# Two graph layers on one core: norms moved to ACT, a sum read from PSUM, rows summed by PE, running sums stored by SyncE

## The chip, the cores and the metric

The kernel runs on one core of a Trainium2 chip, as one program. The metric is the device time of one execution in microseconds; the time before is the median of three runs. An execution was also taken by the hardware profiler, and all rows below come from it. Engines: PE (TensorE, matrix products; its weight loads are listed as PEld), DVE (VectorE), ACT (ScalarE), POOL (GpSimd, which here issues the indirect DMAs), SP (SyncE, which issues all plain DMAs). Sixteen DMA engines move the data between HBM and SBUF.

## What is computed

There are 50,000 nodes with 128 features and 50,000 edges sorted by their destination. A three-layer graph network is added to x, then a two-layer graph attention:

```python
h = relu(layernorm(x))
def sage_gcn(h, W, b):
    agg = segment_sum(h[src], dst, N)
    return ((agg + h) * inv[:, None]) @ W + b          # inv = 1 / (degree + 1)
h = sage_gcn(h, W0, b0); h = relu(layernorm(h, g0, be0))
h = sage_gcn(h, W1, b1); h = relu(layernorm(h, g1, be1))
x = x + sage_gcn(h, W2, b2)
h = relu(layernorm(x))
# twice: q, k, v from h; e = edge features @ We
#   alpha = q[dst] . (k[src] + e) / sqrt(32), softmax over the edges of one dst
#   h = segment_sum(attn * (v[src] + e), dst) + h @ Wskip + bskip
return x + h
```

All is f32. Products by W0, W1 and W2 are made before the sums over edges, so that only 128-wide rows are gathered.

## The kernel before

Edges are laid out 392 to each of the 128 partitions, in order of their destination. A unit is 7 edges of every partition (`J = 7`, `UW = 896` columns, 448 KB); there are `NU = 56` units. The program is a row of stages (functions `..._phase`), parted by barriers of all engines, and every stage but the small ones is a loop over the 56 units, written once for each engine; an engine runs its own list in the order it is written, and semaphores alone tie the lists together. There is no scheduler.

A gathering stage works so. POOL issues seven indirect DMAs a unit (one per edge column, 128 rows of 512 B each) into a ring `R` of eight units. DVE adds up rows of the same destination along a partition: seven `scalar_tensor_tensor` (the scan: row = previous row x `cont` + row), so that the last edge of a destination holds its sum. A product by `lastf` (or `last_inv`) keeps the last ones only, and a second sum adds the node's own row `L`. What follows depends on the stage:

- `sage_phase`, layers 1 and 2: squares (ACT), reduction to the variance (DVE), square root (ACT), inverse and normalisation (DVE), transposes (PE), `relu` with the affine part (ACT), product by w (PE), copy out (ACT). Layer 1 also makes the edge embeddings (angles on DVE, sine on ACT, transposes and products on PE). Layer 2 also makes `t2x`: ACT scales each PSUM row by `inv_e` into the tile `O2`, and DVE adds x (`V`) to it (line 1033).
- `resid_phase`: mean (reduce, line 1434, and subtraction, 1438), squares on ACT, inverse, normalisation and relu in one operation on DVE (1443), then the products for queries and skip.
- `score_phase` and `softmax_phase`: untouched.
- `weighted_phase` runs twice, for the first convolution with `mid` true and for the second with `mid` false. The second multiplies the value rows by the attention, scans them, adds the skip product plus x (`L`, from PSUM, line 1912), keeps the last rows (1931), adds `L` (1933), and POOL writes the rows of every node to the output by an indirect DMA (line 1842).

A destination whose edges run over the end of a partition is put right by a small stage after each loop (`layer_fix_phase`, `resid_fix_phase`, `conv_fix_phase`). It needs the running sum at the first end of a segment in each partition. For this POOL issues a capture after every four units: an indirect DMA of half the ring `R` (14 KB a partition), whose index lets through only those partitions whose segment ends in that chunk, into the table `cap` (`cap0` in layer 1). A gather into a slot waits for the capture of the chunk that held it, and for DVE to be past it. The fix-up stage fetches the row from `cap` by `head_i`.

SP's list is in order too: loads three units ahead, stores as the results come, each behind its semaphore.

## Time and profile before

| | |
|---|---|
| median of three runs | 4759.38 us (4758.93 to 4766.97) |
| the profiled execution | 4758.77 us, span 4757.0 us |
| busy: PE, DVE, ACT, POOL | 3149.1, 3589.0, 1878.5, 2921.4 us |
| granted TensorE clock, mean | 0.751 |
| DMA | 995.91 MB, mean 209 GB/s |

The stages, in us from the start of the span: indexing 1 to 251, first stage 253 to 795, layer 1 799 to 1418, layer 2 1439.8 to 2007, residual 2028.0 to 2645, scores 2667 to 3193, softmax to 3260, weighted sums 3265 to 3549, scores 3566 to 4086, softmax to 4153, scatter stage (weighted sums of the second convolution) 4157 to 4733.6; the small fix-up stages lie between. "Busy" is the time in which an engine worked on instructions; the time in which POOL's own code issues a DMA beside the instruction's recorded duration counts as idle "issue". A granted clock of 0.5 is 1.2 GHz, one of 1.0 is 2.4 GHz.

### The profile page before, as it was taken

How to read it: one execution, taken by the hardware profiler on the slowest of the kernel's cores; microseconds unless marked ns; L12 is line 12 of the kernel's file. 1: busy time of each engine (PE TensorE's matmuls, PEld its weight loads, DVE VectorE, ACT ScalarE, POOL GpSimd, SP SyncE). 2: the span in 40 equal slices, each digit the busy share in tenths (PEclk: the TensorE clock that was granted, in tenths of full speed). 3: DMA queues.
4: the chain of work that ended last, by engine and by line, in shares of the span. 5: the costliest groups of instructions: out<-in, count | busy, mean ns of one | idle time of the engine just before them, and what ended most of it. 6: DMA issues, size and time to landing. Idle time of an engine off the chain costs nothing. (4 is left out here: it accounts for less than half of the span.)

```text
span 4757.0 us, 50740 instructions
## 1 busy us (share of the span) xinstructions
PE 3149.1 (66%) x13592; PEld 2114.4 (44%) x13592; DVE 3589.0 (75%) x7067; ACT 1878.5 (39%) x5113; POOL 2921.4 (61%) x2869
## 2 busy tenths in 40 slices
PE   7157775777773666548777688864777788376552
PEld 2035554566652444424444344443554444254441
DVE  9768886999966888767777366678975767787763
ACT  8147775889873555534444111102431111011110
POOL 0067775766637777577777477750007777177776
PEclk9579998899995555667777677777987877665655
DMA  5057776777755777667777476655976766265552
GB/s 161 24 179 248 257 254 196 224 246 255 248 194 165 235 240 237 217 205 268 260 267 258 158 206 204 196 155 215 374 290 188 208 203 203 84 229 186 185 181 71
DMA packets 542994, 995.91 MB, mean 209 GB/s; under 512 B 148463, under 2 KB 302903, under 8 KB 541902
## 3 DMA queue, kind: packets, MB, share of 16 engines
q1 hardware_dynamic: 443734, 805.40, 51.1%
q0 software_dynamic: 98976, 187.28, 13.7%
q8 instruction: 110, 1.80, 0.2%
q14 instruction: 174, 1.43, 0.1%
HBM read 544.99 MB, written 585.83 MB: 238 GB/s over the span
## 5 line engine op out<-in xcount | busy, mean ns | idle before, releaser
L1782 PE MATMUL psB<-w,hsT 128*128 128x256 f32 x1568 | 564.9, 486 | 0.0
L1842 POOL DMA_INDIRECT out<-C,node_i x392 | 421.7, 1076 | 224.0 <-issue 117.3
L1717 DVE TENSOR_TENSOR KV<-psB,E 128x512 f32<-128x512 f32 x448 | 277.7, 621 | 322.3 <-PE psB L1782 321.8
L1364 POOL DMA_INDIRECT R<-t,gl_i x392 | 434.5, 1108 | 123.0 <-issue 116.7
L679 POOL DMA_INDIRECT R<-in_x,xidx_i x392 | 397.7, 1014 | 148.0 <-issue 119.3
L927 POOL DMA_INDIRECT R<-t,src_i x392 | 387.2, 988 | 148.2 <-issue 115.2
L1757 ACT ACTIVATE hsT<-psA 128x512 f32<-128x512 f32 x224 | 114.9, 542 | 918.1 <-PE psA L1768 916.1
L927 POOL DMA_INDIRECT R<-t,gl_i x392 | 399.9, 1020 | 122.8 <-issue 117.1
L1651 POOL DMA_INDIRECT H<-hx,gl_i x392 | 384.1, 980 | 119.6 <-issue 118.4
L1651 POOL DMA_INDIRECT H<-c,gl_i x392 | 383.7, 979 | 119.5 <-issue 119.5
L1167 PE MATMUL psA<-ident,X 128*128 128x128 f32 x784 | 165.4, 374 | 406.3 <-DVE X L1048 277.9
L1782 PEld LDWEIGHTS psB<-w,hsT 128*128 128x128 f32 x1568 | 319.8, 230 | 146.7 <-issue 82.0
L1010 DVE SCALAR_TENSOR_TENSOR R<-R,cont 128x128 f32<-128x128 f32 x782 | 276.5, 354 | 120.9 <-DMA R<-t,gl_i 85.2
L1975 ACT ACTIVATE hT<-psA 128x512 f32<-128x512 f32 x224 | 114.7, 542 | 592.9 <-PE psA L2004 590.8
L2017 PE MATMUL psB<-w,hT 128*128 128x128 f32 x1568 | 327.3, 368 | 0.0
L1167 PEld LDWEIGHTS psA<-ident,X 128*128 128x128 f32 x784 | 125.7, 192 | 435.7 <-DVE X L1048 292.5
L1180 PE MATMUL psB<-w,hT 128*128 128x128 f32 x1568 | 312.5, 356 | 0.1
L1526 PE MATMUL psB<-w,hT 128*128 128x256 f32 x784 | 311.2, 528 | 0.0
L2017 PEld LDWEIGHTS psB<-w,hT 128*128 128x128 f32 x1568 | 273.6, 261 | 63.7 <-issue 53.0
L1768 PE MATMUL psA<-ident,H 128*128 128x128 f32 x784 | 147.7, 346 | 223.6 <-DMA H<-hx,gl_i 113.1
L1180 PEld LDWEIGHTS psB<-w,hT 128*128 128x128 f32 x1568 | 261.1, 250 | 63.0 <-issue 62.6
L1921 DVE SCALAR_TENSOR_TENSOR R<-R,cont 128x128 f32<-128x128 f32 x782 | 275.5, 352 | 17.9
(402 smaller groups left out, 7625.9 us busy)
## 6 DMA issues: line engine op xcount, KB each, us to landing
t<-O SPq DMA_DIRECT2D x112, 448.0 KB
edge_emb<-E SPq DMA_DIRECT2D x112, 448.0 KB, 4.7
E<-edge_emb SPq DMA_DIRECT2D x112, 448.0 KB, 5.2
vj<-KV SPq DMA_DIRECT2D x112, 448.0 KB, 6.0
V<-vj SPq DMA_DIRECT2D x112, 448.0 KB, 6.5
t<-O SPq DMA_DIRECT2D x56, 462.0 KB
xe<-R SPq DMA_DIRECT2D x56, 448.0 KB
t0e<-O SPq DMA_DIRECT2D x56, 448.0 KB, 3.5
```

Source lines behind the costliest of these rows:

```text
L679: nc.gpsimd.indirect_dma_start(R[:, u % ring, j, :], None, x[:, :], bass.IndirectOffsetOnAxis(st.xidx_i[:, t:t + 1], 0)).then_inc(rows_in[ ...
L927: nc.gpsimd.indirect_dma_start(R[:, u % RING, j, :], None, table[:, :], bass.IndirectOffsetOnAxis(index[:, t:t + 1], 0)).then_inc(rows_in[ ...
L1010: own.mark(nc.vector.scalar_tensor_tensor(row, before, st.cont[:, t:t + 1], row, ALU.mult, ALU.add))
L1167: ins = nc.tensor.transpose(psA[:, 2 * (u % slots) + h, j * P:(j + 1) * P], X[:, u % NB, (lo + j) * P:(lo + j + 1) * P], st.ident[:, :])
L1180: ins = nc.tensor.matmul(bank[:, j * P:(j + 1) * P], hT[:, u % 2, (lo + j) * P:(lo + j + 1) * P], st.w[layer][:, :], start=False, stop=(j ...
L1364: nc.gpsimd.indirect_dma_start(R[:, u % RING, j, :], None, st.t2[:, :], bass.IndirectOffsetOnAxis(st.gl_i[:, t:t + 1], 0)).then_inc(rows_i ...
L1526: ins = nc.tensor.matmul(bank[:, j * 2 * P:(j + 1) * 2 * P], hT[:, u % 2, (lo + j) * P:(lo + j + 1) * P], st.w4[:, 0, 2 * P:4 * P], start= ...
L1651: nc.gpsimd.indirect_dma_start(H[:, v % KB, j, :], None, table[:, :], bass.IndirectOffsetOnAxis(st.gl_i[:, t:t + 1], 0)).then_inc(rows_in[ ...
L1717: nc.vector.tensor_tensor(KV[:, v % VB, lo:lo + n, :, :], psB[:, b, 0:n * 2 * P].rearrange("p (j c d) -> p j c d", c=2, d=P), E[:, v % QB, ...
L1782: ins = nc.tensor.matmul(bank[:, j * 2 * P:(j + 1) * 2 * P], hsT[:, v % 2, (lo + j) * P:(lo + j + 1) * P], st.w4[:, conv, 0:2 * P], start= ...
L1842: nc.gpsimd.indirect_dma_start(out[:, :], bass.IndirectOffsetOnAxis(st.node_i[:, t:t + 1], 0), C[:, u % OB, j * P:(j + 1) * P], None, boun ...
L2017: ins = nc.tensor.matmul(bank[:, j * P:(j + 1) * P], hT[:, u % 2, (lo + j) * P:(lo + j + 1) * P], weights, start=False, stop=(j == n - 1))
```

## The change

Five edits, in four stages:

1. In layers 1 and 2, the residual stage and the scatter stage the captures go. SP stores the running sums of every unit (`R`) to a table `sums` (`keep_sums`), and a gather into a slot waits for the store of the unit that held it. The fix-up stages fetch their row from `sums` by `fix_self`. `cap0` is gone; `cap` is still used by the first weighted sums. The ring keeps its eight units (`GB = 8`).
2. Layer 2: ACT normalises (seven products of 128 columns by a scale per row); DVE's inverse goes to the front of its iteration. ACT scales the product rows by `inv_e` in place in PSUM, and DVE adds x reading PSUM, in two halves, right after the scan of a unit; PE's next products wait for these sums (`tx`) and not for ACT's scaling.
3. Residual stage: `bn_stats` on DVE for mean and variance, seven a unit, and small operations on their halves; ACT normalises, subtracts the mean and takes the relu in one operation per row. The squares on ACT are gone.
4. Layer 1: the order of ACT's square root and sine alternates from unit to unit.
5. The second call of `weighted_phase` is a function of its own, `scatter_phase`: ACT scales the last sums into `RL`, PE adds them to the skip product by a product with the identity, and DVE makes the output row with one sum from PSUM, two units later than the scan.

```diff
             for u in range(NU):
-                if u >= RING:
-                    if u % CHUNK == 0:
-                        pool.wait_ge(*captured(u // CHUNK - 2))
-                    pool.wait_ge(s["xe"], u - RING + 2)
-                if u >= RING - 1 and u % CHUNK == CHUNK - 1:
-                    capture(u // CHUNK - 1)
+                if u >= GB:
+                    pool.wait_ge(kept[u % GB], 16 * (u // GB))
+                    pool.wait_ge(s["xe"], u - GB + 2)
                 pool.sem_inc(s["fence"], 1)
...
+            def keep_sums(u):
+                sp.wait_ge(s["xe"], u + 1)
+                sp.dma_start(edge_unit(st.sums, u).rearrange("p (j d) -> p j d", d=P), R[:, u % GB, :, 0:P]
+                             ).then_inc(kept[u % GB], 16)
...
+                if 1 <= k <= NU:
+                    keep_sums(k - 1)
...
             def with_x(u):
-                dve.wait_ge(s["o2"], 2 * u + 2)
                 dve.wait_ge(x_in[u % VB], 16 * (u // VB + 1))
-                nc.vector.tensor_tensor(O2[:, u % OB, :], O2[:, u % OB, :], V[:, u % VB, :], ALU.add
-                                        ).then_inc(s["tx"], 1)
+                if u >= OB:
+                    dve.wait_ge(stx[u % OB], 16 * (u // OB))
+                for h, (lo, n) in enumerate(HALVES):
+                    part = slice(lo * P, (lo + n) * P)
+                    dve.wait_ge(s["o2"], 2 * u + h + 1)
+                    nc.vector.tensor_tensor(O2[:, u % OB, part], psB[:, 2 * (u % slots) + h, 0:n * P],
+                                            V[:, u % VB, part], ALU.add).then_inc(s["tx"], 1)
...
             for k in range(NU + 6):
+                if not embed and 2 <= k < NU + 2:
+                    inverse(k - 2)
                 if k < NU:
                     sums(k)
+                if not embed and k >= 6:
+                    with_x(k - 6)
...
+            def normalise(u):
+                act.wait_ge(s["rs"], u + 1)
+                act.wait_ge(s["sq"], u + 1)
+                for j in range(J):
+                    x = X[:, u % NB, j * P:(j + 1) * P]
+                    ins = act.activation(x, x, ACT.Copy, scale=rs[:, u % 2, j:j + 1])
+                ins.then_inc(s["nm"], 1)
...
+                act.wait_ge(s["o"], 2 * u + 2)
                 for h, (lo, n) in enumerate(HALVES):
                     for j in range(n):
                         t = u * J + lo + j
-                        ins = act.activation(O2[:, u % OB, (lo + j) * P:(lo + j + 1) * P],
-                                             psB[:, 2 * (u % slots) + h, j * P:(j + 1) * P], ACT.Copy,
-                                             scale=st.inv_e[:, t:t + 1])
+                        y = psB[:, 2 * (u % slots) + h, j * P:(j + 1) * P]
+                        ins = act.activation(y, y, ACT.Copy, scale=st.inv_e[:, t:t + 1])
...
                 if 1 <= k <= NU:
-                    deviation(k - 1)
-                    if embed:
+                    if not embed:
+                        deviation(k - 1)
+                    elif k % 2:
+                        deviation(k - 1)
                         encode(k - 1)
+                    else:
+                        encode(k - 1)
+                        deviation(k - 1)
...
-                        pe.wait_ge(s["o" if embed else "o2"], 2 * (u - slots) + h + 1)
+                        pe.wait_ge(s["o" if embed else "tx"], 2 * (u - slots) + h + 1)
...
-                own.link(nc.vector.tensor_reduce(total[:, u % 2, :], a, AX.X, ALU.add))
-                if u >= CB:
-                    dve.wait_ge(sc[u % CB], 16 * (u // CB))
-                    dve.wait_ge(s["tp"], 2 * (u - CB) + 2)
-                nc.vector.scalar_tensor_tensor(wide(C[:, u % CB, :]), per_row(total[:, u % 2, :]), -1.0 / P, a,
-                                               ALU.mult, ALU.add).then_inc(s["mean"], 1)
...
-                nc.vector.scalar_tensor_tensor(c, c, 0.0, per_row(rs[:, u % 2, :]), ALU.max, ALU.mult
-                                               ).then_inc(s["nm"], 1)
+                for j in range(J):
+                    own.mark(nc.vector.bn_stats(stats[:, j, :], a[:, j, :]))
...
+                for j in range(J):
+                    ins = act.activation(C[:, u % CB, j * P:(j + 1) * P], A[:, u % AB, j * P:(j + 1) * P], ACT.Relu,
+                                         scale=rs[:, u % 2, j:j + 1], bias=shift[:, u % 2, j:j + 1])
+                ins.then_inc(s["nm"], 1)
```

The core of the new `scatter_phase` (DVE, ACT, PE; its POOL list is the one of before without captures, and SP stores the sums as above, four units late):

```diff
+            def rows(u):
+                dve.wait_ge(x_in[u % XB], 16 * (u // XB + 1))
+                if u >= OB:
+                    dve.wait_ge(scat[u % OB].sem, gone[u % OB] + 16 * J * (u // OB))
+                for h, (lo, n) in enumerate(HALVES):
+                    dve.wait_ge(s["y"], 2 * u + h + 1)
+                    part = slice(lo * P, (lo + n) * P)
+                    ins = nc.vector.tensor_tensor(C[:, u % OB, part], psB[:, 2 * (u % 2) + h, 0:n * P],
+                                                  X1[:, u % XB, part], ALU.add)
...
+            for k in range(NU + 2):
+                if k < NU:
+                    sums(k)
+                if k >= 2:
+                    rows(k - 2)
...
+                for j in range(J):
+                    t = u * J + j
+                    ins = act.activation(RL[:, u % 2, j * P:(j + 1) * P], R[:, u % GB, j, :], ACT.Copy,
+                                         scale=st.lastf[:, t:t + 1])
...
+                    if u >= 2:
+                        pe.wait_ge(s["c"], u - 1)
...
+                    pe.wait_ge(s["rl"], u + 1)
+                    nc.tensor.matmul(bank[:, 0:n * P], st.ident[:, :], RL[:, u % 2, lo * P:(lo + n) * P],
+                                     start=False, stop=True).then_inc(s["y"], 1)
```

On DVE in the residual stage, one unit of before, from one scan to the next (`total` is the mean's sum, `rs` the inverse deviation of the unit two back):

```order
L1427 SCALAR_TENSOR_TENSOR R<-R,cont 128x128 [waits phase_sem19,phase_sem15,phase_sem1,rows_in3,phase_sem6]
L1427 SCALAR_TENSOR_TENSOR R<-R,cont 128x128 [waits phase_sem1] x6
L1430 TENSOR_TENSOR A<-R,last_inv 128x896 [waits phase_sem1]
L1432 TENSOR_TENSOR A<-A,L 128x896 [waits phase_sem1]
L1434 TENSOR_REDUCE total<-A 128x7 [waits phase_sem2]
L1438 SCALAR_TENSOR_TENSOR C<-total,A 128x896 [waits phase_sem7,phase_sem23,phase_sem1]
L1453 RECIPROCAL rs<-sd 128x7 [waits phase_sem5,phase_sem3]
L1443 SCALAR_TENSOR_TENSOR C<-C,rs 128x896 [waits phase_sem1]
```

and now:

```order
L1436 SCALAR_TENSOR_TENSOR R<-R,cont 128x128 [waits phase_sem1] x6
L1439 TENSOR_TENSOR A<-R,last_inv 128x896 [waits phase_sem1]
L1441 TENSOR_TENSOR A<-A,L 128x896 [waits phase_sem1]
L1444 BN_STATS stats<-A 128x6 [waits phase_sem2]
L1444 BN_STATS stats<-A 128x6 x6
L1450 TENSOR_TENSOR apart<-stats 128x7 [waits phase_sem1]
L1451 TENSOR_TENSOR total<-stats 128x7
L1452 TENSOR_TENSOR both<-stats 128x7
L1453 SCALAR_TENSOR_TENSOR apart<-apart 128x7 [waits phase_sem1]
L1457 TENSOR_TENSOR ve<-both,apart 128x7 [waits phase_sem4,phase_sem1]
L1463 RECIPROCAL rs<-sd 128x7 [waits phase_sem6,phase_sem4]
L1464 SCALAR_TENSOR_TENSOR shift<-total,rs 128x7 [waits phase_sem1]
```

Four operations over 896 columns remain as two; the reduction, the subtraction and the normalisation are gone, and seven `BN_STATS` and six small operations on seven columns stand in their place.

On PE in the scatter stage, one unit's products of before (`hT` are the transposed rows of the skip product):

```order
L2014 MATMUL psB<-bias,ones 128x512 [waits phase_sem7]
L2017 MATMUL psB<-w,hT 128x128 [waits phase_sem5]
L2017 MATMUL psB<-w,hT 128x128 x3
L2014 MATMUL psB<-bias,ones 128x384 [waits phase_sem7]
L2017 MATMUL psB<-w,hT 128x128 [waits phase_sem5]
L2017 MATMUL psB<-w,hT 128x128 x2
```

and now:

```order
L2139 MATMUL psB<-bias,ones 128x512 [waits phase_sem5]
L2143 MATMUL psB<-w,hT 128x128 [waits phase_sem7]
L2143 MATMUL psB<-w,hT 128x128 x3
L2146 MATMUL psB<-RL,ident 128x512 [waits phase_sem4]
L2139 MATMUL psB<-bias,ones 128x384 [waits phase_sem5]
L2143 MATMUL psB<-w,hT 128x128 [waits phase_sem7]
L2143 MATMUL psB<-w,hT 128x128 x2
L2146 MATMUL psB<-RL,ident 128x384 [waits phase_sem4]
```

The bank of a half is closed by a product with the identity, which waits for ACT's scaled sums (`rl`), and is opened only after DVE has made the row of two units before (`c`).

On ACT in layer 2, one iteration of before:

```order
L1091 ACTIVATE hT<-psA,gb 128x512 [waits phase_sem9,phase_sem7]
L1091 ACTIVATE hT<-psA,gb 128x384 [waits phase_sem9,phase_sem7]
L1100 ACTIVATE O<-psB 128x512 [waits phase_sem9,phase_sem26]
L1100 ACTIVATE O<-psB 128x384 [waits phase_sem9]
L1109 ACTIVATE O_4<-psB,inv_e 128x128 [waits phase_sem30]
L1109 ACTIVATE O_4<-psB,inv_e 128x128 x6
L1078 ACTIVATE SQ<-X 128x896 [waits phase_sem4,phase_sem2]
L1084 ACTIVATE sd<-ve 128x7 [waits phase_sem6,phase_sem4]
```

and now:

```order
L1102 ACTIVATE hT<-psA,gb 128x512 [waits phase_sem10,phase_sem8]
L1102 ACTIVATE hT<-psA,gb 128x384 [waits phase_sem10,phase_sem8]
L1111 ACTIVATE O<-psB 128x512 [waits phase_sem10,phase_sem37]
L1111 ACTIVATE O<-psB 128x384 [waits phase_sem10]
L1121 ACTIVATE psB<-psB,inv_e 128x128 [waits phase_sem11]
L1121 ACTIVATE psB<-psB,inv_e 128x128 x6
L1094 ACTIVATE X<-X,rs 128x128 [waits phase_sem3,phase_sem6]
L1094 ACTIVATE X<-X,rs 128x128 x6
L1081 ACTIVATE SQ<-X 128x896 [waits phase_sem4,phase_sem2]
L1087 ACTIVATE sd<-ve 128x7 [waits phase_sem6,phase_sem4]
```

The normalisation of the unit two back stands between the scaling and the squares of the new unit, and the scaling waits for the copies of its own unit (`phase_sem11`).

## Rows read from the trace of the kernel before

**Rows 1.** Busy time by stretch: layers 1, 2, residual, scores, weighted sums, scatter.

```profile
core 0: us, PE busy (x) PEld busy (x) DVE busy (x) ACT busy (x) POOL busy (x), PEclk, DMA share, GB/s
799.00:1418.00 619.00, 447.64 (x2464) 352.64 (x2464) 536.84 (x1064) 513.72 (x839) 401.33 (x406) 0.91 0.72 230
1439.00:2008.00 569.00, 334.05 (x1288) 249.60 (x1288) 456.70 (x784) 283.70 (x728) 414.96 (x406) 0.57 0.72 227
2028.00:2646.00 618.00, 450.79 (x1400) 254.92 (x1400) 455.12 (x728) 277.95 (x1176) 454.18 (x406) 0.72 0.73 250
2667.00:3194.00 527.00, 416.59 (x1400) 242.54 (x1400) 348.21 (x784) 57.54 (x112) 385.07 (x393) 0.78 0.66 196
3265.00:3550.00 285.00, 221.78 (x1288) 168.33 (x1288) 271.87 (x840) 116.33 (x224) 13.91 (x14) 0.88 0.96 360
4157.00:4734.00 577.00, 319.80 (x1288) 240.21 (x1288) 394.01 (x672) 59.07 (x112) 435.42 (x406) 0.58 0.55 179
```

**Rows 2.** Groups by line on POOL: gathers, scatter writes, captures.

```profile
L1364 POOL DMA_INDIRECT R<-t,gl_i x392 | 434.5, 1108 | 123.0 <-issue 116.7 <-POOLq L67 3.8 <-DVE A L1432 2.1
L1842 POOL DMA_INDIRECT out<-C,node_i x392 | 421.7, 1076 | 224.0 <-issue 117.3 <-DVE C L1933 106.5 <-DMA out<-C,node_i 0.3
L927 POOL DMA_INDIRECT R<-t,gl_i x392 | 399.9, 1020 | 122.8 <-issue 117.1 <-POOLq L67 3.6 <-DVE X L1016 1.5
...
L912 POOL DMA_INDIRECT cap<-R,cap_i x28 | 29.2, 1042 | 74.1 <-issue 44.4 <-DVE X L1016 29.7
L1349 POOL DMA_INDIRECT cap<-R,cap_i x14 | 19.6, 1403 | 12.2 <-DVE A L1432 8.3 <-issue 4.0
```

**Rows 3.** Timeline, residual stage, one unit (start, length, engine, line).

```profile
2320.10 1.09 DVE L1430 TENSOR_TENSOR A<-R,last_inv 128x896 f32<-128x896 f32 x1
2320.16 1.85 POOL L1364 DMA_INDIRECT R<-t,gl_i  x1 [0.30 <-issue]
2321.23 1.09 DVE L1432 TENSOR_TENSOR A<-A,L 128x896 f32<-128x896 f32 x1
2322.32 0.94 POOL L1364 DMA_INDIRECT R<-t,gl_i  x1 [0.30 <-issue]
```

**Rows 4.** Timeline, scatter stage: writes beside a PSUM sum and a scan.

```profile
4197.34 1.28 DVE L1912 TENSOR_TENSOR L<-psB,L 128x512 f32<-128x512 f32 x2
4197.47 0.98 POOL L1842 DMA_INDIRECT out<-C,node_i  x1 [0.30 <-issue]
...
4198.66 0.35 DVE L1921 SCALAR_TENSOR_TENSOR R<-R,cont 128x128 f32<-128x128 f32 x1
4198.76 1.11 POOL L1842 DMA_INDIRECT out<-C,node_i  x1 [0.30 <-issue]
```

**Rows 5.** Groups by line on DVE and ACT, whole program.

```profile
L1427 DVE SCALAR_TENSOR_TENSOR R<-R,cont 128x128 f32<-128x128 f32 x391 | 138.0, 353 | 130.2 <-DMA R<-t,gl_i 117.7
L1466 ACT ACTIVATE SQ<-C 128x128 f32<-128x128 f32 x392 | 115.5, 296 | 331.7 <-DVE C L1438 331.7
```

**Rows 6.** Timeline, fix-up stage: a reduction of one 128-wide row.

```profile
2017.60 0.29 DVE L1279 TENSOR_REDUCE ve<-SQ 128x1 f32<-128x128 f32 x1
```

**Rows 7.** Timeline: last gather of layer 2; last gather and last ACT work of the residual.

```profile
1975.08 1.82 POOL L927 DMA_INDIRECT R<-t,gl_i  x1 [0.30 <-issue]
...
2603.25 1.06 POOL L1364 DMA_INDIRECT R<-t,gl_i  x1 [0.30 <-issue]
...
2644.76 0.38 ACT L1490 ACTIVATE O<-psB 128x256 f32<-128x256 f32 x1 [0.24 <-PE psB L1526]
```

**Rows 8.** Groups by line on DVE and PE, scatter stretch 4157 to 4734.

```profile
L2017 PE MATMUL psB<-w,hT 128*128 128x128 f32 x784 | 192.7, 418 | 0.0
...
L1931 DVE TENSOR_TENSOR C<-R,lastf 128x896 f32<-128x896 f32 x56 | 61.2, 1093 | 52.4 <-DMA out<-C,node_i 51.2
```

**Rows 9.** Groups by line on ACT and DVE, layer 1, 799 to 1418.

```profile
L1118 ACT ACT_TABLE_LOAD x56 | 71.8, 1283 | 1.0
...
L998 DVE CAST gl_i<-R 128x7 int32<-128x7 f32 x56 | 9.9, 177 | 29.9 <-DMA R<-t,src_i 28.1
```

479 lines of the change are left out of this document (274 added, 205 removed).

## The prediction

> **What bounds the kernel now.** I read the views in this order: busy time by stretch, the POOL groups, the timeline of one unit, then the waits of the single lines. The chain of waits on the page ends inside the last fix-up stage and says nothing of the rest, because barriers part the stages; so each stage is read by itself.
>
> The stretches [rows 1] show POOL busy for 415 us of 569 in layer 2, 454 of 618 in the residual stage and 435 of 577 in the scatter stage. That looks like slack, but between two indirect DMAs POOL always needs another 0.30 us of issue (117 us over 384 gaps, [rows 2]). In layer 2: 392 gathers x 1.020 + 392 x 0.305 + 13 captures x (1.04 + 0.30) = 400 + 120 + 17 = 537 us. The last gather starts at 1975.1 and lasts 1.8 [rows 7], that is 537 us after 1439.8: POOL never stood still. The residual stage gives 434.5 + 120 + 13 x (1.40 + 0.30) = 577, and the last gather ends at 2604.3 [rows 7], 576 after 2028.0. In the scatter stage 435 + 123 leaves 18 us of the 577, all ahead of the first write. So three stages are bound by the rate at which POOL issues. DVE in them waits for landings: 118 us before the first scan [rows 5], 51 before L1931 [rows 8].
>
> Why does a gather last 1.02 us in one stage and 1.11 in another? The timeline [rows 3] tells: one that starts 0.06 us into a 1.09 us sum of two SBUF tiles lasts 1.85 us, which is what is left of the DVE operation (1.03) and 0.82 more; the next, which starts beside none, lasts 0.94. In the scatter stage a write that starts 0.13 us into a sum whose first input is PSUM lasts 0.98, and one that starts inside a scan (two SBUF inputs, 0.35 us) lasts 1.11 [rows 4]. So the floor is 0.94 + 0.31 = 1.25 us per gather and 0.98 + 0.305 = 1.285 per scatter write; what lies above is time blocked by DVE operations with two SBUF inputs: 392 x 0.08 = 31 us in layer 2, 392 x 0.168 = 66 in the residual stage, 392 x 0.096 = 38 in the scatter stage [rows 2].
>
> The Trainium skill, page "SBUF — State Buffer", section "Who interferes with whom", says that a VectorE instruction with two SBUF inputs blocks a GpSimd one that reads SBUF, and one with at most one does not. By that rule the trace agrees. The same page, section "SBUF: two separate sides", has a warning that lays starved descriptors to VectorE's 2-port perf modes; read alone, the sums here would block nothing and taking them away would free nothing, and the time would be that of rival 1. The trace speaks against it: the blocked gather stands beside a sum of two tiles.
>
> Layer 1 is different: DVE is busy for 537 us of 619 [rows 1], waits 28 for its first rows [rows 9], and the 1,064 gaps between its instructions and the drain of the pipeline are the rest. It is DVE's own.
>
> **The change part by part**, against the profiled execution (4758.77 us, span 4757.0).
>
> *Captures gone.* POOL loses 13 captures ahead of the last gather: 17 us in layer 2, 22 in the residual stage, 13 x 1.285 = 17 in the scatter stage. In layer 1 they lie beside DVE and give nothing. Their replacement is 56 stores of 448 KB on SyncE in each of four stages, so the cost moves to the DMA engines. The stretch of the weighted sums [rows 1] moves four such tables in 0.96 x 285 = 274 us of all engines: 68 us for one. New DMA work: layer 2 0.72 x 569 + 68 = 478, scatter 0.55 x 577 + 68 = 385: hidden under POOL. Residual: 0.73 x 618 + 68 = 519, or 9.27 us a unit, against a POOL period of 9.1 (below): the store is the next bound there. In layer 1 the rows are cut out of 132-wide ones, so packets are of 512 B. No row shows such a store alone; the score stage (one gather, two loads, one store in such packets) uses 0.66 x 527 = 348 us, and layer 2 says 410 - 4 x 68 = 138 for a gather, so 348 - 138 - 136 = 74. Below, 68 (as the wide form); above, 136 (as much as a gather). I take 74: 446 + 74 = 520 of 619, hidden; with 136 it is 582, still less than 619.
>
> *Layer 2, the norm on ACT.* DVE loses L1048 and its two-SBUF sum L1033 becomes two sums that read PSUM; wide operations that block POOL go from four to two per unit. The pair that stays (L1014, L1016) follows itself directly, so I leave two thirds of the 31 us: 20 (bounds 0 and 31). POOL: 392 x 1.25 + 20 = 510 instead of 537: -27. ACT gets seven products of 128 columns at 0.296 [rows 5], 2.1 us on top of 283.7/56 = 5.1: 7.2 of a 9.1 us unit, hidden while gathers run. In the drain, when ACT works without pause, it isn't: two units x 2.1 us, plus the wait of the in-place scaling for the copies before it (5 x 0.3) and one later start: +6. Layer 2: -21.
>
> *Residual.* DVE loses L1434, L1438 and L1443 (three of 1.09) and gets seven BN_STATS of 128 columns, five small operations and one more in the inverse. BN_STATS is in no row: below, 0.18 (a seven-wide cast, [rows 9]), above, 0.353 (a scan, [rows 5]); I take the 128-wide reduction, 0.29 [rows 6], so 2.0 us. A unit of DVE: scans 2.5, two wide 2.2, BN_STATS 2.0, seven small 1.3, gaps 0.3 = 8.3, or 8.8 at the upper bound; below 9.27, hidden. POOL is left with the same wide pair as layer 2, so the same 20 us: 490 + 20 = 510. The DMA engines want 519. Last gather at 519 instead of 576: -57. The tail (2604.3 to 2645.1, [rows 7], PE and ACT in turns) stays, with +2 for the two norms in it. -55.
>
> *Scatter.* DVE loses L1931 and L1933; of three wide blocking operations one stays, so 38 us become 13. ACT scales the sums (7 x 0.296), hidden at 59 us of 577. PE gets two identity products over as many columns as its seven products by w, 192.7/56 = 3.4 us a unit [rows 8]: 5.7 + 3.4 = 9.1 at the granted 0.58. The same plain work takes 221.8/56 = 4.0 at 0.88 [rows 1]. I price it at nothing: four C buffers stand between PE and POOL, and the period is 9.1 to 9.2. It is the thinnest cover here. The first write needs three units of scans and the cold products, about 17 us as now. 17 + 392 x 1.285 + 13 = 534 instead of 575: -41.
>
> *Layer 1* keeps its DVE order. ACT loads 56 tables fewer (1.28 each, [rows 9]) but is not waited for: 0, with -5 to +20. The smaller zero stores, the extra semaphores and the fix-ups that read the new table: 0.
>
> Sum: -21 - 55 - 41 = -117, so 4642 for that execution. It lies 0.6 us under the median of the three runs (4759.38); I predict 4642.
>
> **The rivals.**
>
> 1. *The long gathers are not cured.* POOL may meet the remaining DVE operation as often as it met the one removed, since both run in step with landings. For it: a few places in the unit hold most long gathers. Against: those that begin beside one-SBUF operations are at the floor [rows 4]. Then layer 2 keeps 31, the residual 66 (490 + 66 = 556 for 519) and the scatter 38: +11 + 37 + 25 gives 4715.
>
> 2. *The DMA engines.* If packets take 20% longer with five more tables in flight, the residual stage needs 519 x 1.2 = 623 for 562 in all, and layer 1 624 plus what it lacks at its ends, some 15 over now: 4642 + 61 + 15 = 4718. Against: the weighted sums run at 0.96 and 360 GB/s [rows 1], the residual stage would need (250 x 618 + 25,700)/562 = 321.
>
> 3. *Better still.* POOL meets nearly none of the remaining operations, and DMA packets overlap: 20 and 13 us go, the residual's last gather is at 495 rather than 519: 4585.
>
> 4. *PE bounds the scatter stage.* At the low clock a unit of 9.1 us plus waits for C of 1 us: 56 x 10.1 + 17 = 583, +49: 4691.
>
> 5. *Slower.* BN_STATS makes DVE the bound of the residual stage. It has 6.3 us of other work a unit, so it decides from (9.27 - 6.3)/7 = 0.42 us each. At 0.75, twice and a half the 128-wide reduction, the unit is 11.6 us, the stage 56 x 11.6 + 43 = 693: 4642 + 131 = 4773. Against: nothing 128 wide on DVE takes over 0.36.
>
> **How the numbers follow.** Forecast 0.58; rival 1 0.13; rival 2 0.10; rival 3 0.09; rival 4 0.06; rival 5 0.04. The range 4585 to 4716 reaches to rivals 1 and 3 where they come in full and leaves out their far ends, half of rival 2 and rival 5: under 2 in 10. The forecast's own range is 4615 to 4675. Faster by over 0.2% (about what a measurement of this kernel can tell from no change) takes all but rival 5 and the far end of rival 2: 0.94; within 0.2% 0.02; slower 0.04.
>
> **What would show it.** In the profile after: POOL's gathers near 0.99 us in layer 2 and the residual, scatter writes near 1.01; no capture; last gather of each 510 to 520 us from its start; layer 1 within 5 us of 619; DMA share of the residual above 0.90; the tail of layer 2 at 36 us. BN_STATS over 0.42, gathers still at 1.1, DVE idle over 100 us for landings in the residual, or PE without idle time in the scatter stage would each prove a step wrong.

## The result and the profile after

The changed kernel takes 4638.38 us (median of 4 runs, 4624.47 to 4648.92); the kernel before, in the same series, 4759.16. The ratio is 0.9741, 95% interval 0.9714 to 0.9767: 2.6% faster, 4 us below the 4642 forecast. The profiled execution took 4645.16 us, its span is 4643.4.

The stages, from the first to the last instruction of each, in the two profiled executions:

| stage | before | after | change | forecast | same code in other kernels below |
|---|---|---|---|---|---|
| first (not touched) | 541.2 | 535.6 | -5.6 | | 534.1 to 549.9 |
| layer 1 | 618.6 | 618.5 | -0.1 | 0 | 616.8 to 618.7 |
| layer 2 | 567.4 | 556.1 | -11.3 | -21 | 551.1 to 556.1 |
| residual | 617.1 | 551.6 | -65.5 | -55 | 543.0 to 554.7 |
| both score stages (not touched) | 1045.9 | 1051.0 | +5.1 | | |
| scatter | 575.9 | 541.5 | -34.4 | -41 | 537.0 to 541.5 |

The last column matters: it holds the same stage in all profiled kernels whose code for it is the same, and the stage moves by 5 to 16 us between them, except layer 1. So the misses of 10, 10 and 7 us are read with that beside them. Against the means of those kernels, the changed one included (553.8, 548.3 and 538.8), the changes are -14, -69 and -37; of the kernel before there is one profile only.

Busy time by stretch (columns as in [rows 1]), of the kernel after: layer 1, layer 2, residual, scatter.

```profile
794.00:1413.00 619.00, 469.62 (x2464) 355.00 (x2464) 536.64 (x1064) 443.16 (x784) 389.49 (x392) 0.89 0.87 270
1435.00:1992.00 557.00, 309.72 (x1288) 241.49 (x1288) 397.57 (x784) 401.95 (x1120) 397.04 (x392) 0.63 0.82 277
2012.00:2564.00 552.00, 419.35 (x1400) 244.54 (x1400) 395.56 (x1288) 313.96 (x784) 395.10 (x392) 0.75 0.89 325
4079.00:4621.00 542.00, 338.13 (x1512) 211.98 (x1512) 271.26 (x560) 168.75 (x504) 406.11 (x392) 0.82 0.69 236
```

Beside [rows 1]: POOL has 392 operations where it had 406; DVE loses 59 us in layer 2, 59 in the residual and 123 in the scatter; ACT gains 118, 36 and 110. The DMA share rises everywhere. In the scatter stage the mean granted PE clock went from 0.58 to 0.82 of 2.4 GHz, so PE now spends more of the stage at the upper of its two levels (2.4 GHz, against 1.2). Its busy time hardly grew (320 to 338), although it has the identity products besides. That these products are what holds the clock up fits, but no run takes them away alone.

The groups of POOL, kernel after (scatter writes; gathers of layer 2, the residual and layer 1), beside [rows 2]:

```profile
L2018 POOL DMA_INDIRECT out<-C,node_i x392 | 406.1, 1036 | 223.0 <-issue 114.2 <-DVE C L2082 108.4 <-DMA out<-C,node_i 0.3
L912 POOL DMA_INDIRECT R<-t,gl_i x392 | 397.0, 1013 | 122.8 <-issue 119.2 <-POOLq L68 3.7
L1367 POOL DMA_INDIRECT R<-t,gl_i x392 | 395.1, 1008 | 123.0 <-issue 119.2 <-POOLq L68 3.8
...
L912 POOL DMA_INDIRECT R<-t,src_i x392 | 389.5, 994 | 157.1 <-issue 121.1 <-POOLq L68 29.1 <-DVE X L1007 3.5
```

In the residual the mean gather fell from 1108 to 1008 ns, which alone is 39 us; with the 22 of the captures that is the move of its last gather from 576 to 514 us after the stage's start. In layer 2 it fell only from 1020 to 1013.

### The profile page after: what moved, and what is told of

Read it like the earlier page. It is cut to its first block and busy times, and to the rows that moved or that the text cites. A ratio compares the mean times of both kernels' runs of the same rounds, so it can differ in the third digit from the quotient of the medians.

```text
span 4643.4 us, 52239 instructions
## 1 busy us (share of the span) xinstructions
PE 3135.1 (68%) x13816; PEld 2068.1 (45%) x13816; DVE 3349.2 (72%) x7515; ACT 2070.0 (45%) x5449; POOL 2804.8 (60%) x2813
## 5 line engine op out<-in xcount | busy, mean ns | idle before, releaser
L2018 POOL DMA_INDIRECT out<-C,node_i x392 | 406.1, 1036 | 223.0 <-issue 114.2
L912 POOL DMA_INDIRECT R<-t,src_i x392 | 389.5, 994 | 157.1 <-issue 121.1
L912 POOL DMA_INDIRECT R<-t,gl_i x392 | 397.0, 1013 | 122.8 <-issue 119.2
L1367 POOL DMA_INDIRECT R<-t,gl_i x392 | 395.1, 1008 | 123.0 <-issue 119.2
L1001 DVE SCALAR_TENSOR_TENSOR R<-R,cont 128x128 f32<-128x128 f32 x782 | 276.3, 353 | 141.2 <-DMA R<-t,gl_i 108.5
L1197 PE MATMUL psB<-w,hT 128*128 128x128 f32 x1568 | 314.7, 358 | 7.8 <-ACT hT L1102 7.8
L1197 PEld LDWEIGHTS psB<-w,hT 128*128 128x128 f32 x1568 | 261.9, 251 | 70.9 <-issue 58.1
L1184 PE MATMUL psA<-ident,X 128*128 128x128 f32 x784 | 137.6, 327 | 199.8 <-ACT hT L1102 106.2
L849 PE MATMUL psB<-w,hT 128*128 128x128 f32 x1568 | 241.5, 296 | 0.0
L1719 DVE COPY_PREDICATED Q<-goes_on_i,Q 128x128 f32<-128x128 int32 x782 | 234.7, 300 | 8.4 <-issue 0.2
L1786 PEld LDWEIGHTS psA<-ident,H 128*128 128x128 f32 x784 | 122.4, 182 | 253.2 <-DMA H<-hx,gl_i 124.3
L1221 PE MATMUL psB<-we,eaT 128*128 128x256 f32 x784 | 231.2, 444 | 3.2 <-ACT eaT L1136 1.6
L2082 DVE TENSOR_TENSOR C<-psB,X 128x512 f32<-128x512 f32 x112 | 70.0, 625 | 220.3 <-DMA out<-C,node_i 203.1
```

The costliest lines, as they stand in the source:

```text
L849: ins = nc.tensor.matmul(bank[:, j * P:(j + 1) * P], hT[:, i % 2, (lo + j) * P:(lo + j + 1) * P], st.w[0][:, :], start=False, stop=(j == n ...
L912: nc.gpsimd.indirect_dma_start(R[:, u % GB, j, :], None, table[:, :], bass.IndirectOffsetOnAxis(index[:, t:t + 1], 0)).then_inc(rows_in[u ...
L1001: own.mark(nc.vector.scalar_tensor_tensor(row, before, st.cont[:, t:t + 1], row, ALU.mult, ALU.add))
L1197: ins = nc.tensor.matmul(bank[:, j * P:(j + 1) * P], hT[:, u % 2, (lo + j) * P:(lo + j + 1) * P], st.w[layer][:, :], start=False, stop=(j ...
L1367: nc.gpsimd.indirect_dma_start(R[:, u % GB, j, :], None, st.t2[:, :], bass.IndirectOffsetOnAxis(st.gl_i[:, t:t + 1], 0)).then_inc(rows_in[ ...
L1786: ins = nc.tensor.transpose(psA[:, 2 * (v % 2) + h, j * P:(j + 1) * P], H[:, v % KB, lo + j, :], st.ident[:, :])
```

## What was open after the result

Three stages still run at POOL's rate (floor 0.94 + 0.31 us per gather, 0.98 + 0.31 per scatter write), and what lies above the floor is 28 us in layer 2, 26 in the residual and 21 in the scatter. Theory A, the prediction's: each VectorE operation with two SBUF operands blocks a gather that starts inside it, so each one removed gives its share. Theory B: how many gathers meet an operation is set by where it falls in the unit, because VectorE starts on landings and so runs in step with the gathers; removing or moving one shifts all others. Rivals to both: DMA engines at a share of 0.89, or VectorE's busy time as such.

To count, each gather is booked under the VectorE operation that is in progress 0.1 us after it starts, over all 392 gathers of a stage in the trace.

## Captures for stores, alone

```
- capture(u // CHUNK - 1)      # POOL, indirect, every 4 units
+ keep_sums(k - 1)             # SyncE, every unit, in layers 1, 2, residual, scatter
```
(in the kernel before; all else of it stays)

> The kernel before with one edit alone: captures go, SyncE stores the running sums (layers 1 and 2, residual, scatter). Issue theory: only the captures' own time on GpSimd leaves, 17 us in layer 2, 22 in the residual, 17 in the scatter, 0 in layer 1 (its stage ends with VectorE): about 4703 us, ratio 0.988, stages 550, 595 and 559; the mean gather stays near 1.06 us in layer 2 and 1.12 in the residual. Rival (the DMA engines bind): the stores take back what the captures give, ratio 0.995 or more.

4709.13 us, ratio 0.9887 (0.9861 to 0.9913). Stages: layer 1 619.7, layer 2 557.4 (-10), residual 594.9 (-22), scatter 559.8 (-16). The issue theory held in the residual and the scatter and gave 10 of its 17 us in layer 2; the rival (ratio 0.995 or more) is out. Layer 2 and the residual of this kernel:

```profile
1439.00:1997.00 558.00, 331.41 (x1288) 248.06 (x1288) 456.19 (x784) 283.80 (x728) 405.41 (x392) 0.57 0.85 276
2018.00:2613.00 595.00, 450.39 (x1400) 252.53 (x1400) 455.02 (x728) 277.72 (x1176) 439.48 (x392) 0.72 0.85 301
```

Its two POOL groups, residual and layer 2:

```profile
L1341 POOL DMA_INDIRECT R<-t,gl_i x392 | 439.6, 1121 | 123.0 <-issue 119.1 <-POOLq L67 3.9
L913 POOL DMA_INDIRECT R<-t,gl_i x392 | 405.4, 1034 | 122.9 <-issue 119.2 <-POOLq L67 3.7
```

Two things follow. The price of the captures, 22 and 17, came out to 1 us in the residual and the scatter, but in the residual 5 of the 22 are a shorter tail (40.8 to 36.1 us) and the mean gather rose from 1108 to 1121. In layer 2, 17 us of captures went and 10 came, because the mean gather rose from 1020 to 1034: the gathers that take the captures' places meet something. And layer 2 is at 557.4 here with the norm and the sum with x still on VectorE, against 556.1 in the changed kernel (553.8 in the mean of its code): the other two edits of layer 2 seem to have brought 1 to 4 us. In the residual they brought 43: of its gathers in this kernel, 54, about one per unit, are booked to the old mean subtraction (L1420) and last 1.78 us on average; (1.78 - 0.94) x 54 = 45. One of them:

```profile
2309.14 1.09 DVE L1420 SCALAR_TENSOR_TENSOR C<-total,A 128x896 f32<-128x896 f32 x1
2309.23 1.83 POOL L1341 DMA_INDIRECT R<-t,gl_i  x1 [0.30 <-issue]
```

## Layer 2 with the norm back on VectorE

```
- ACT: for j in range(J): act.activation(x, x, ACT.Copy, scale=rs[...])
+ DVE: nc.vector.tensor_tensor(X, X, per_row(rs), ALU.mult)        # layer 2, 128x896
```

> The changed kernel with one edit undone in layer 2: VectorE normalises again (one 896-column operation with two SBUF operands per unit, 1.08 us), ScalarE no more. First theory (an operation costs what it blocks, and the tail what ScalarE adds): GpSimd's excess over its floor rises by the share of gathers that it meets, last gather 516 -> 521 to 527, and the time behind it falls from 36 to 40 us to 31 to 34, so layer 2 stays within 3 us of 554: the edit was worth nothing. Rival (the prediction's term): locks only, the stage gets 9 us longer or more.

4654.04 us, ratio 0.9773 (0.9746 to 0.9800). Layer 2 takes 577.8 us, 22 more than in the changed kernel and 20 more than in the kernel above, which has the norm on VectorE and the sum with x from SBUF as well. My first theory fell: its bracket for the last gather ended at 527 and it came at 547. The tail did shrink, 39.9 to 31.0 us. The rival (locks only, 9 us longer or more) has the right cause: the mean gather rose from 1013 to 1091 ns, 31 us over 392 gathers. It left out the shorter tail. POOL's group, and from the timeline one gather beside the norm (start, length, engine, line):

```profile
L912 POOL DMA_INDIRECT R<-t,gl_i x392 | 427.6, 1091 | 122.8 <-issue 119.2 <-POOLq L68 3.7
```

```profile
1629.46 1.08 DVE L1048 TENSOR_TENSOR X<-X,rs 128x896 f32<-128x896 f32 x1
1629.54 1.82 POOL L912 DMA_INDIRECT R<-t,gl_i  x1 [0.31 <-issue]
```

The same place in the timeline of the kernel with the stores alone:

```profile
1600.47 0.94 POOL L913 DMA_INDIRECT R<-t,gl_i  x1 [0.30 <-issue]
...
1600.59 1.08 DVE L1040 TENSOR_TENSOR X<-X,rs 128x896 f32<-128x896 f32 x1
1601.70 1.14 DVE L1025 TENSOR_TENSOR O<-O,V 128x896 f32<-128x896 f32 x1
1601.72 0.94 POOL L913 DMA_INDIRECT R<-t,gl_i  x1 [0.30 <-issue]
```

It is the same operation, 1.08 us, once per unit. In the first kernel 45 gathers start inside it and last 1.80 us on average, 45 x 0.86 = 39 us; the wide pair that stays is met 7 us more cheaply there, which leaves about the 31. In the second 7 are booked to it, all at the floor: the gather begins 0.12 us ahead of it, and the next one 0.02 us into the sum that follows, and neither is blocked. So an identical operation costs 39 us or nothing, by where the gather falls: 0.08 us inside it or 0.12 us ahead. The two kernels differ in the sum with x and in ScalarE's work too, so what moved the gather is not isolated. But each gather goes by theory A's lock and the number of locks by theory B's placing, and that is why the parts of layer 2 don't add.

## One operand or two: a pair

```
# residual, after the seven BN_STATS (x1 per unit); scatter, after the scans (x2 per unit)
+ nc.vector.tensor_reduce(extra, a, AX.X, ALU.add)      # one_input
+ nc.vector.tensor_tensor(extra, a, a, ALU.mult)        # two_input
```

> The changed kernel with an idle VectorE operation added: in the residual one sum over 896 columns per unit, in the scatter two, each reading ONE SBUF operand. Lock theory: GpSimd's mean per gather stays at 1.01 us and per scatter write at 1.04; +0 to +10 us in all, by chained waits alone. Rival (what counts is VectorE's busy time, or how late rows are ready): the same cost as the twin with two operands.

> Twin of the kernel with one operand: the added 896-column operations (one per unit in the residual, two in the scatter) read TWO SBUF operands and write SBUF, with about the same VectorE time. Lock theory: each meets a GpSimd issue and blocks it for what is left of it: mean gather in the residual 1.01 -> 1.04 to 1.06 (+10 to +20 us), mean scatter write 1.04 -> 1.10 to 1.14 (+25 to +40 us), 4675 to 4700 us in all. Rival: equal to the twin.

4645.96 us (ratio 0.9747, 0.9722 to 0.9773) and 4664.46 us (0.9783, 0.9757 to 0.9809). The whole times lie 18 us apart; the intervals of the ratios overlap, though all four runs of the first (4639.82 to 4651.44) lie below all four of the second (4653.13 to 4669.23). The stages tell more. The scatter stretch with one operand, with two, and the group of the writes with one, with two:

```profile
4084.00:4627.00 543.00, 340.88 (x1512) 213.90 (x1512) 392.25 (x672) 168.73 (x504) 403.47 (x392) 0.81 0.69 236
```

```profile
4084.00:4645.00 561.00, 334.36 (x1512) 208.62 (x1512) 392.87 (x672) 168.84 (x504) 420.83 (x392) 0.83 0.67 229
```

```profile
L2021 POOL DMA_INDIRECT out<-C,node_i x392 | 403.5, 1029 | 228.5 <-issue 117.6 <-DVE C L2087 110.6 <-DMA out<-C,node_i 0.3
```

```profile
L2021 POOL DMA_INDIRECT out<-C,node_i x392 | 420.8, 1074 | 232.2 <-issue 116.4 <-DVE C L2087 115.5 <-DMA out<-C,node_i 0.3
```

A write beside an added operation with two operands, from the timeline:

```profile
4413.66 1.09 DVE L2077 TENSOR_TENSOR extra<-R 128x896 f32<-128x896 f32 x1
4413.74 1.86 POOL L2021 DMA_INDIRECT out<-C,node_i  x1 [0.30 <-issue]
```

VectorE is busy 392.3 and 392.9 us, 121 more than in the changed kernel. With one operand the stage takes 542.7 us (changed kernel 541.5) and every write that starts inside an added operation is at the floor, 0.98. With two it takes 560.1, POOL 17 us longer, and the 61 writes booked to the added operations average 1.38: 24 us above the floor, less 7 us because fewer and shorter locks fall under the weighting product that both kernels have. VectorE's time as such costs nothing; the second SBUF operand does. The rival of equal cost is out. The twins differ in one more point: the first writes 7 columns, the second 896. But beside the sums that read one operand from PSUM and write 512 or 384 columns to SBUF (L2087) the writes stay at 0.98 in both kernels, so it isn't the writing. The 17 us are fewer than the 25 to 40 that I expected.

In the residual the pair showed nothing: last gather at 518.5 and 518.6, mean 1019 both. Of the gathers of the two-operand twin, 17 are booked to the added operation and all last 0.94 (mean 0.944): 10 start 0.03 to 0.04 us ahead of it and 7 in its last 0.13 us, none between. My 10 to 20 us there was wrong, for theory B's reason.

## The stores taken away

```
- keep_sums(...)                                   # all four stages
- pool.wait_ge(kept[u % GB], 16 * (u // GB))
```

> The changed kernel without the stores of running sums and the waits on them; the fix-up stages fetch some other row, so the rows of lists that cross partitions come out other than they should. Issue theory: 0 in layer 1, layer 2 and the scatter, at most 5 us in the residual, so 4630 to 4640 us. Rival (DMA engines bind the residual at a share of 0.89): about 54 us of DMA time of 16 engines leave it, 20 us or more from that stage, 4618 or less.

4632.79 us, ratio 0.9727 (0.9703 to 0.9751): 0.1% less than the changed kernel (0.9741), within the intervals. Stages: 618.1, 549.5, 548.7, 537.0. Residual and layer 1:

```profile
2007.00:2556.00 549.00, 423.84 (x1400) 245.44 (x1400) 395.47 (x1288) 312.47 (x784) 395.32 (x392) 0.75 0.80 280
...
797.00:1415.00 618.00, 465.46 (x2464) 364.42 (x2464) 536.67 (x1064) 441.85 (x784) 388.85 (x392) 0.89 0.71 229
```

The last gather of the residual ends 514.7 us in, without the stores, and 514.3 with them. The stages lie inside or at the lower edge of what the same code gave elsewhere (layer 2 is 1.6 us under it). So the DMA engines do not bind the residual at a share of 0.89; the term "519, the DMA engines want it" had no force. The store itself costs 0.89 x 552 - 0.80 x 549 = 52 us of all engines there, 77 in layer 2, 68 in the scatter and 100 in layer 1 (0.87 x 619 - 0.71 x 618), where the forecast took 68 for the first three and 74 (up to 136) for layer 1.

## The scatter's mask on VectorE

```
- act.activation(RL[row], R[row], ACT.Copy, scale=lastf)      # x7
+ nc.vector.tensor_tensor(RL, R, per_row(lastf), ALU.mult)    # 128x896
```

> The changed kernel; in the scatter stage VectorE instead of ScalarE masks the sums for TensorE (one 896-column operation with two SBUF operands per unit, VectorE 271 -> 331 us busy of 541). Lock theory: mean scatter write 1.036 -> 1.06 (two such operations cost 17 us), the stage +6 to +12 us. Rival (VectorE is idle half the time, so nothing): 0.

4640.69 us, ratio 0.9756 (0.9738 to 0.9775). The scatter stage takes 545.8 us, the mean write is 1047 ns: 4 us over the changed kernel's profile, 7 over the mean of the eight profiles of the plain stage. VectorE has over 200 us free. The 36 writes booked to the mask average 1.12, 5 us above the floor. This agrees with locks (a bit below the expected 1.06); since the eight profiles spread over 4.5 us, it would not carry the point without the pair above.

## Layer 1: who is waited for

```
# l1_order
- if k % 2: deviation, encode   else: encode, deviation
+ deviation, encode
# l1_three: ACT normalises rows 4 to 6, DVE rows 0 to 3.   l1_all: ACT all seven, as in layer 2
```

> The changed kernel with ScalarE's alternating order of deviation and encode in layer 1 undone (table loads 56 -> 111, 70 us more ScalarE time). Theory (VectorE bounds the stage): 0, layer 1 stays within 2 us of 618.5. Rival (ScalarE on the path): +10 us or more.

> The changed kernel; in layer 1 the normalisation of rows 4 to 6 of each unit goes from VectorE (which does rows 0 to 3) to ScalarE. Theory (VectorE's own chain bounds layer 1, the gathers are done 101 us earlier): VectorE loses 3/7 of a 1.08 us operation per unit, 56 x 0.4 = 22 us, ScalarE gains 3 x 0.31 per unit and has 175 us free: layer 1 at 595 to 600 us, 4617 us in all. Rival (ScalarE's order or the chain between the two engines bounds it): 0 or longer.

> The changed kernel; layer 1 takes layer 2's way, all seven rows normalised by ScalarE. VectorE's busy time falls by 60 us to 476, ScalarE's rises by 7 x 56 x 0.31 = 121 to 564 us. Theory: ScalarE becomes the bound with little slack, layer 1 at 575 to 600 us. Rival (each unit's chain over the two engines gets longer than VectorE's saving): 619 us or more.

4633.36 (ratio 0.9742), 4620.45 (0.9706, 0.9690 to 0.9722) and 4630.85 us (0.9728). Layer 1 takes 618.6, 600.6 and 617.7. The three stretches, in that order, and two lines of the waits of the third:

```profile
794.00:1413.00 619.00, 440.85 (x2464) 345.67 (x2464) 536.41 (x1064) 513.89 (x839) 389.65 (x392) 0.93 0.87 270
```

```profile
808.00:1409.00 601.00, 451.60 (x2464) 349.44 (x2464) 515.37 (x1064) 490.22 (x952) 430.32 (x392) 0.91 0.89 278
```

```profile
806.00:1425.00 619.00, 436.41 (x2464) 340.74 (x2464) 474.81 (x1008) 547.84 (x1176) 404.53 (x392) 0.94 0.86 270
```

```profile
DVE rs L1046 <- ACT sd L1082: 68.1, 30, 8.7
...
ACT X L1089 <- DVE rs L1046: 1.3, 2, 0.8
```

70 us of ScalarE time come and go without a trace in the stage (that edit of the change was worth nothing, as forecast). Taking 21 us from VectorE takes 18 from the stage (13 from the median of the whole, in one series). Taking 62 us from it and giving ScalarE 105 takes 1: VectorE now waits 68 us for ScalarE's deviation, and ScalarE only 1 for VectorE's inverse. My 575 to 600 for that one was wrong. I had looked at ScalarE's sum of 564 alone; it came to 548, but ScalarE is now the bound, and what it cannot avoid comes on top: 37 us of waits for VectorE's rows, nearly all before the first ones, and 30 for PE's products, 616 in all.

## Fusing the wide pair

```
- tensor_tensor(x, R, per_row(lastf), mult); tensor_tensor(x, x, L, add)     # 128x896 each
+ per row j, behind the running sum of row j+1:
+   scalar_tensor_tensor(x[j], R[j], lastf[j], L[j], mult, add)              # 128x128
```

> The changed kernel; in layers 1 and 2 and the residual the two 896-column operations (sum times flag, plus self row; 2 x 1.09 us per unit) become one 128-column operation per row, laid behind the next row's running sum, as the first weighting stage has it (0.26 us each when interleaved; a chained running sum alone 0.35). VectorE 4.85 -> 3.75 us per unit. Theory: layer 1 (VectorE-bound) loses 50 to 60 us until the gathers bind it, at 555 to 565; in layer 2 and the residual the long locks (28 and 26 us of excess) go, last gather 516 -> 500 and 514 -> 500, 10 to 14 us each; total 4550 to 4570 us. Rival (DMA engines bind the residual at 519): no gain there, 4565 to 4580. Rival (the 128-column operations block as much): layer 2 and the residual unchanged.

> The fused kernel with rows 4 to 6 of layer 1's normalisation on ScalarE besides. Theory: layer 1 is by then bound by the gathers and its tail, so 0 to -10 us against the fused kernel. Rival (VectorE still binds it): -18 us, as the edit alone gave.

4636.23 us (ratio 0.9733, 0.9708 to 0.9758) and 4624.70 (0.9707, 0.9675 to 0.9739). VectorE lost 45 us of busy time in each of the three stages (layer 2: 397.6 to 352.7, and 13 more of the short gaps between its instructions), but the stages came to 587.6, 580.6 and 559.7 (and 560.6, 575.8, 562.2 with three rows on ScalarE): layer 2 is 25 and 20 us longer than in the changed kernel, the residual 8 and 11. Both gains expected in the gathering stages turned to losses. Layer 1 gained 31 of the expected 50 to 60 us: its mean gather is 1073 ns, where the changed kernel has 994 and the second fused kernel 1002, and VectorE waits 57 us for landings, 28 before. The second kernel took 27 us from it, where 0 to 10, or the rival's 18, were expected. So the totals of 4550 to 4570 were missed. The gathers' group and, from the timeline, a burst, both in layer 2 of the fused kernel:

```profile
L912 POOL DMA_INDIRECT R<-t,gl_i x392 | 424.1, 1082 | 122.8 <-issue 119.2 <-POOLq L68 3.7
```

```profile
1528.97 0.35 DVE L1004 SCALAR_TENSOR_TENSOR R<-R,cont 128x128 f32<-128x128 f32 x1
1529.12 2.58 POOL L912 DMA_INDIRECT R<-t,gl_i  x1 [0.30 <-issue]
1529.23 0.35 DVE L1008 SCALAR_TENSOR_TENSOR X<-R,lastf,L 128x128 f32<-128x128 f32 x1
...
1530.28 0.61 DVE L1008 SCALAR_TENSOR_TENSOR X<-R,lastf,L 128x128 f32<-128x128 f32 x2
1530.80 1.15 DVE L1035 TENSOR_TENSOR O<-psB,V 128x512 f32<-128x512 f32 x2
```

The gather starts inside one short operation and lasts 2.58 us: to the end of the whole burst (1530.89) and 0.81 more. Interleaved operations overlap (0.26 us apart, 0.35 long), so by the profile's rows there is no moment without an operation with a second SBUF operand. In the kernels with chained running sums each one waits for the last (0.39 us apart), and a gather booked to them averages 0.97 and never passes 1.07. In the fused kernel's layer 2 the 145 gathers booked to the short operations average 1.32, and 13 last 2.58 or 2.59. So it isn't the operation's length that counts but the unbroken run of two-operand work.

## Both findings in one kernel

```
# layer 1 alone: the fused rows, and rows 4 to 6 normalised by ScalarE
```

> The changed kernel with two edits in layer 1 alone: a 128-column operation per row in place of the two 896-column ones, and rows 4 to 6 normalised by ScalarE; layer 2 and the residual keep the wide operations. Theory (a burst of interleaved 128-column operations blocks a gather for its whole length, which costs where the gathers bind and is paid for where VectorE binds): layer 1 as in the fused kernel with three rows, 560 to 575 us; layer 2 back from 576 to 550 to 556, the residual from 562 to 545 to 552; about 4580 us in all (4570 to 4595). Rival (the losses in layer 2 and the residual of the fused kernels came from run-to-run placing of the gathers, not from the operations): layer 2 and the residual stay at 560 to 580, total 4610 or more.

4574.53 us (5 runs, 4571.21 to 4589.44), ratio 0.9614 (0.9595 to 0.9633): 1.3% below the changed kernel's ratio, the intervals well apart. Layer 1, layer 2 and residual:

```profile
795.00:1357.00 562.00, 433.09 (x2464) 336.68 (x2464) 469.49 (x1344) 483.15 (x952) 393.23 (x392) 0.94 0.93 297
1380.00:1936.00 556.00, 308.39 (x1288) 239.83 (x1288) 397.64 (x784) 402.83 (x1120) 397.80 (x392) 0.65 0.83 277
1956.00:2499.00 543.00, 409.98 (x1400) 238.91 (x1400) 395.36 (x1288) 313.54 (x784) 389.75 (x392) 0.78 0.90 330
```

Layer 1 is 57 us shorter, layer 2 and the residual are back at their places, so their losses above came from the fused rows and not from chance. Layer 1's last gather is now at 512 us as in the other stages: it too is bound by POOL and a tail of 50 us. It gets there with a DMA share of 0.93. All of this lies in the expected brackets but the residual, 2 us below its own.

## Why the prediction was right, and where it wasn't

*The bound.* That three stages run at POOL's rate, and that DVE operations with two SBUF operands are what lies above it: shown, by the pair of kernels in the scatter stage. By the rule of the Trainium skill, page "SBUF — State Buffer", section "Who interferes with whom" (two SBUF inputs block, one does not), this comes out as measured. The Trainium skill says in the same page, section "SBUF: two separate sides", that whoever starts first gets the pair for the whole instruction and the other fully blocks. The trace agrees in one direction: gathers that start ahead of an operation last 0.94 all the same. It speaks against the other direction: a wide operation with two SBUF operands that starts inside a running gather is not held off (1.08 us at 1600.59, with 0.82 us of the gather left; over all profiles here the mean of such operations is 1.09 us, as of those that meet no gather), and the measurement decides. A bullet of "Who interferes with whom" in the Trainium skill also infers that a two-input sum does not stall a DMA issued by GpSimd, because writing descriptors needs the other interface. The gathers at 1.82 and 2.58 us show that it does stall an indirect one; that one also takes its indices from SBUF, and no run here tells the two apart.

*Residual, -55, came -65.5.* Two terms of the sum were mis-sized, by some 5 us each. The floor of 519 by the DMA engines did not exist (514.7 without any store): the last gather ends at 514, and not at the prediction's own 510, because the locks are 26 us for 20. And the tail shrank from 40.8 to 37.2, where +2 was forecast. It is 36.1 already with the stores alone, and over the kernels with this code it is 34.0 to 38.7, so its cause stays open. BN_STATS cost less too, without effect on the sum, since it was taken as hidden:

```profile
L1444 DVE BATCH_NORM_STATS2 stats<-A 128x6 f32<-128x128 f32 x392 | 81.3, 279 | 1.9
...
L1492 ACT ACTIVATE C<-A,shift,rs 128x128 f32<-128x128 f32 x392 | 157.1, 508 | 0.0
```

One takes 279 ns from start to end (0.29 taken), but seven in a row take 81.3/56 = 1.45 us, not 2.0, as they overlap; a unit of DVE is busy for 395.6/56 = 7.1 us, not 8.0 (8.3 with gaps). The captures came near the 22 as said. The gain beyond the captures (43 us) is about the size of what one operation cost (45): the mean subtraction that 54 gathers met.

*Layer 2, -21, came -11.* The failed step is "I leave two thirds of the 31 us: 20". The locks stayed at 28: in the kernel after, 53 gathers start inside the first operation of the wide pair and average 1.32. The pair that stays is met in nearly each unit, where the sum that was taken away (the norm) might have been met in none or in all, by the experiments above. To scale blocked time by the number of operations that remain was wrong; the count of gathers that meet each one is to be read off, and it holds only for the layout that it was read in. That is 6 us of the 10: the last gather ends at 516, not 510. The rest is the tail, 39.9 us for 36, and it is this execution more than the term: over the eight profiled kernels with this code the tail is 34.8 to 39.9, 37.1 in the mean, and it follows the granted clock of its stretch (34.8 us at 0.80, 35.5 at 0.78, 37.3 at 0.73, 38.6 at 0.71, 39.9 at 0.67). With the norm back on VectorE it is 31.0, so the norm costs 6 us there in the mean, as forecast. Here PE waits 2.49 us for ScalarE's seven products, and from there on has the lower level (last gather, then one unit of the drain, then the rest of it):

```profile
1950.40 0.94 POOL L912 DMA_INDIRECT R<-t,gl_i  x1 [0.30 <-issue]
...
1974.99 2.17 ACT L1094 ACTIVATE X<-X,rs 128x128 f32<-128x128 f32 x7
1977.21 1.75 PE L1184 MATMUL psA<-ident,X 128*128 128x128 f32 x7 [2.49 <-ACT X L1094]
```

```profile
1977.00:1991.50 14.50, 10.85 (x39) 8.02 (x39) 3.83 (x7) 11.24 (x32) 0.00 (x0) 0.50 0.53 207
```

*Scatter, -41, came -34.* The mis-sized term is again the locks that remain: 392 x (1.036 - 0.982) = 21 us, not 13. Of the writes, 43 are booked to the weighting product that stays (L2060) and average 1.43. Captures came out at 16 to 17. The thin cover held: PE is busy 338 us of 542 and waits for ScalarE 32 us ahead of the identity products, and the writes still follow each other at 1.34 us, POOL's own rate.

*Layer 1, 0.* Right, and the store's price too small (100 of DMA time for 74), without effect. *The rivals.* Rival 1 (not cured) came in part: in layer 2, where 28 of 31 us stayed, while the residual keeps 26 of 66 and the scatter 21 of 38. Rival 3 (better still) did not come, as those locks show, though its DMA half was right. 2 (DMA engines), 4 (PE) and 5 (BN_STATS at 0.42 and more) are out by the numbers above. Gathers at 1.01 rather than 0.99 and scatter writes at 1.04 rather than 1.01 were the forecast's signs that missed, and a DMA share of 0.89 for "above 0.90". The total was hit more closely than its parts, -113.6 in the profiled pair for -117: +10, -10 and +7 nearly cancel, and so do the stages that nobody touched (-5.6 and +5.1). That closeness is luck. What was foreseen is the mechanism, the captures' price and which stages gain; what failed is scaling the locks by the number of operations that remain.

The first stage, the same code in all kernels, shows the placing by itself. Its gathers, in the kernel with the mask on VectorE (534.1 us) and in the one with three rows of layer 1 on ScalarE (549.9):

```profile
L678 POOL DMA_INDIRECT R<-in_x,xidx_i x392 | 390.6, 996 | 147.9 <-issue 119.3 <-POOLq L68 28.6
L678 POOL DMA_INDIRECT R<-in_x,xidx_i x392 | 407.1, 1039 | 147.6 <-issue 119.2 <-POOLq L68 28.4
```

The 16 us between the two executions are all in the gathers (last one 509.9 and 526.3 us in). Of these, 13 are under one operation, the norm (L755): 85 gathers booked at 1.04 us in the first, 88 at 1.19 in the second. What stays open is what sets that placing from one execution to the next. Nor was it tried to shift an operation by a chosen time to find the layout with no meeting at all; the last gather of layer 2 would come 28 us sooner.

## What to carry to other kernels

Where GpSimd issues indirect DMAs back to back, list for each VectorE operation with two SBUF operands how many issues start inside it and how long they last; an operation of 1.09 us that was met in most of 56 units cost 39 to 45 us here, the same one met in none cost nothing, and any edit reshuffles the list, so a gain is to be measured and not added up. There, two long operations behind chained short ones did better than an unbroken run of short ones; where VectorE itself was the bound, the unbroken run won. Moving work between two engines pays by the bound one's time only until the other one, with its own unavoidable waits, becomes the bound.

## What the runs showed of the hardware

- An indirect DMA issue that starts inside a run of overlapping two-SBUF-operand operations lasts to the end of the run and about 0.82 us more for a gather (2.58 us at 1529.12, 1.82 inside a single one), 0.86 for a scatter write (1.86); its floor is 0.94 for a gather and 0.98 for a scatter write. Nothing happens to one that starts ahead of the operation or up to 0.03 us inside it; from 0.05 us on it is blocked, in between both occur. The operation itself takes 1.09 us in the mean, with or without a gather running when it starts.
- BN_STATS of 128 float32 columns: 279 ns from start to end, 0.21 us each in a row. Two 128-column scalar_tensor_tensor interleaved: 0.26 us each; chained: 0.39.
- ScalarE's activation of 128 columns with scale and bias by partition: 508 ns in the mean, 0.40 each in a row (157.1/392); with a scale alone 0.31 (120.1/392 in the scatter stage).
- A store of 448 KB by SyncE per unit costs 52 to 77 us of all 16 DMA engines over 56 units where rows are contiguous, 100 where they are cut from wider ones. A DMA share of 0.89 did not bind the residual (last gather at 514.3 us, at 514.7 without the stores, share 0.80); the best kernel's layer 1 ran at 0.93, and no run takes its stores away.
